# Laying the one-hot blocks of a counting loop column by value, with each key stored twice

## The chip, the core and the metric

The kernel runs on one core of a Trainium2 chip. The core has five engines with instruction streams of their own: TensorE (PE in the profile, with its weight loads shown apart as PEld), VectorE (DVE), ScalarE (ACT), GpSimd (POOL) and SyncE (SP). They share the on-chip memory SBUF and PSUM, the memory that TensorE adds into, and they meet at semaphores. The metric is the time of one execution of the program on the device, in microseconds.

## The reference, cut to what matters

```python
def reference(x, adj, ..., L0_ffn_edge_index):
    x = x + gnn(layernorm(x), adj, ...)           # 32 graphs of 256 nodes, 128 channels
    x = x + ffn(layernorm(x), ..., edge_index)
    return x

def ffn(x, W_gat, att_src, att_dst, ..., edge_index):     # 524288 edges drawn over 32768 nodes, of which 8192 exist
    h = (x_flat @ W_gat).reshape(M, HEADS, NUM_EXPERTS)
    src, dst = edges with a self loop for each node
    e = leaky_relu(a_src[src] + a_dst[dst])
    alpha = softmax of e over the edges of each dst        # segment_max, exp, segment_sum
    agg = segment_sum(h[src] * alpha, dst) + b_gat         # graph attention
    scores = layernorm(agg).mean over heads
    gates = softmax of the two best of four experts
    return sum over experts of gate * (gelu(x @ W1 + b1) @ W2 + b2)
```

An edge whose source or destination lies past the last node is clamped to it. So there are two kinds of edges that count: those whose source is a real node, which are few, and the "far" ones, whose source is the last node. A far edge gives the same value whatever its index, so for these the kernel needs only their number for each destination node. Those numbers are the **far counts**.

## The kernel before, in words

The program is written engine by engine; what an engine does stands in program order, and the engines wait for each other at semaphores. Its stages, by the times of the profile:

1. To about 400 us: the graph network on 32 graphs, and beside it the sort of the edges' keys on VectorE.
2. About 407 to 675 us: the experts' products on TensorE with GELU on ScalarE, while VectorE goes on sorting. From 449 us on GpSimd gathers rows of a table in DRAM: 384 indirect DMAs (line 592, `rows[:, g, c, o, :]`), each for 128 rows, in four parts `g` of 96 gathers. Their order is fixed, and each gather's indices come from SBUF (`idxT`).
3. About 675 to 816 us: the far counts. They are the place of the change.
4. From 816 us on: for each part `g` of 0 to 3, the attention weights, the sums over the gathered rows, the gates and the combination of the experts' outputs. ScalarE begins a part with `by_heads(g)` (line 1053), which waits for that part's 96 gathers.

The far counts work as follows. VectorE has 1064 far keys in each of 128 partitions (`FARCOLS` = 76 blocks of `FB` = 14 columns). A destination index of 13 bits is split into its low 7 bits (`far_lo`, 128 values) and its high 6 bits (`far_hi`, 64 values). For a block of 14 columns VectorE writes two one-hot blocks in bf16 by comparing with a counting pattern (`iota_lo`): `hot_lo` (128 values for each column, line 1433) and `hot_hi` (64 values, line 1435). TensorE then makes one product for each of the 14 columns (line 773, `counts`), with `hot_lo` of that column as the 128x128 weights and `hot_hi` of that column as the 64 moving columns, and all 1064 products add up in one PSUM region `ps_F` of 128x64.

In memory a one-hot block lies value by column: the 14 columns of a value are neighbours, so the 128 values of one column, which one product reads, stand 28 bytes apart.

There are two buffers for each one-hot block. `hot_block(b, k)` on VectorE waits until TensorE has finished block `b - 2` (`hot_used`), and `counts` of block `b` on TensorE waits for VectorE's block `b` (`hot_built`). Blocks 0 and 1 are built at 622 to 625 us, long before TensorE comes to them; the other 74 run in a loop. After the last block VectorE copies the counts out of PSUM (line 1444), checks a total, and the parts of stage 4 begin.

Line 1424 and line 1426 write `far_lo` and `far_hi` from 32-bit integers before block 0. Line 1552 (`hots_of`, in stage 4) writes another one-hot block in bf16, with each key read again and again along the innermost dimension. Line 856 makes the products from it, whose weights of 128 columns and 144 moving columns are each contiguous.

Of the kernel before, what the change touches and what calls it, by code (L numbers as in the profile page):

```python
# [24 lines left out]
P = 128  # L25
# [3 lines left out]
TILES = M // P  # L29
# [6 lines left out]
ROW = 2 * HEADS + HK  # L36
OWN = M // P
# [9 lines left out]
K_REAL, K_FAR = 2048, 1 << 23  # L47
LEVCOLS = (ECOLS // SEG) * KEEP1
FB = 14
SKIP_FAR, FULL_FAR, REST_FAR, FARCOLS = 6, 36, 104, 76 * FB  # L50
# [21 lines left out]
def build(nc, x, adj, eps, W1, b1, rms_w, W2, b2, W_gat, att_src, att_dst, b_gat, ln_g, ln_b,  # L72
# [4 lines left out]
    with ctx:  # L77
        def sb(name, shape, dt=fp32):
            return ctx.enter_context(nc.sbuf_tensor("sb_" + name, shape, dt))
# [44 lines left out]
        def region(at):  # L124

            def take(shape, dt=fp32):
# [9 lines left out]
                if len(shape) > 1:  # L136
# [75 lines left out]

        iota_lo = sb("iota_lo", [P, P, FB], bf16)
        far_lo = sb("far_lo", [P, LEVCOLS], bf16)
        far_hi = sb("far_hi", [P, LEVCOLS], bf16)
        iota_own = sb("iota_own", [P, OWN])
# [58 lines left out]
        half_block = P * FB // 2  # L275
        hot_lo = [late[:, k * half_block:(k + 1) * half_block].bitcast(bf16).rearrange("p (n c) -> p n c", c=FB) for k in range(2)]
        hot_hi = [late[:, (4 + k) * half_block // 2:(5 + k) * half_block // 2].bitcast(bf16).rearrange("p (n c) -> p n c", c=FB)
                  for k in range(2)]
# [5 lines left out]
        by_head = [iota_lo.rearrange("p a b -> p (a b)").bitcast(fp32)[:, k * OWNED:(k + 1) * OWNED] for k in range(2)]  # L284
        slow = [m[:, :].bitcast(fp32)[:, 0:TILES // 2 * ROW].rearrange("p (t c) -> p t c", c=ROW) for m in (far_lo, far_hi)]
        a_dst = sb("a_dst", [P, TILES, HEADS])
# [236 lines left out]
        def _(pool):  # L523
# [11 lines left out]
            pool.memset(st0[:, HEADS:ROW], 0.0).then_inc(s["zero_done"], 1)  # L535
            pool.iota(iota_lo[:, :, :], pattern=[[1, P], [0, FB]], base=0, channel_multiplier=0, allow_small_or_imprecise_dtypes=True).then_inc(s["iotas"], 1)
            pool.iota(iota_own[:, :], pattern=[[1, OWN]], base=0, channel_multiplier=0, allow_small_or_imprecise_dtypes=True).then_inc(s["iotas"], 1)
# [88 lines left out]
        def _(pe):  # L626
# [143 lines left out]
            def counts(b, k, first, end):  # L770
                pe.wait_ge(s["hot_built"], b + 1)
                for c in range(FB):
                    last = nc.tensor.matmul(ps_F, hot_lo[k][:, :, c], hot_hi[k][:, :, c],  # L773
                                            start=(first and c == 0), stop=(end and c == FB - 1))
                last.then_inc(s["hot_used"], 1)
# [329 lines left out]
        def _(dve):  # L1105
# [6 lines left out]
            def plink(ins):  # L1112

                prep_n[0] += 1
                ins.then_inc(s["prep"], 1)
                dve.wait_ge(s["prep"], prep_n[0])
# [306 lines left out]
            dve.wait_ge(s["far_taken"], 1)  # L1423
            plink(V.tensor_copy(far_lo[:, 0:FARCOLS], far_i))
            plink(V.tensor_scalar(far_i, k1, 7, None, ALU.logical_shift_right))
            plink(V.tensor_scalar(far_hi[:, 0:FARCOLS], far_i, -float(K_FAR >> 7), None, ALU.add))

            def hot_block(b, k):  # L1430

                some(dve, s["hot_used"], b - 1, None)
                V.tensor_tensor(hot_lo[k], far_lo[:, bass.ds(b * FB, FB)].unsqueeze(1).to_broadcast([P, P, FB]),  # L1433
                                iota_lo[:, :, :], ALU.is_equal)
                V.tensor_tensor(hot_hi[k], far_hi[:, bass.ds(b * FB, FB)].unsqueeze(1).to_broadcast([P, OWN, FB]),  # L1435
                                iota_lo[:, 0:OWN, :], ALU.is_equal).then_inc(s["hot_built"], 1)

# [350 lines left out]
```

## Time and profile before

| | us |
|---|---|
| median of 3 runs | 1077.13 (1077.02 to 1078.18) |
| the profiled execution | 1078.19 |
| span of its trace, first to last instruction | 1076.4 |

Busy shares of the span, from the page of the profile: PE 71%, DVE 79%, POOL 60%, ACT 42%. No engine is busy throughout, and the stages have different limits, so these shares tell little of what a change in one stage is worth. What has to be read is which wait ends last at the stage's two ends, and who waits for whom inside it.

A row of a timeline has the start in us from the start of the span, the duration in us, the engine, the line, the operation and its tiles, the shape, the count of instructions merged into the row, and in brackets the idle time of that engine before it with what ended it.

### The profile page before, as it was taken

The page shows a single profiled execution, that of the slowest core. Times are in us where ns is not written, and L with a number is a line of the kernel's source. Part 1 is how long each engine was busy: PE and PEld are TensorE (multiplying, and loading weights), DVE is VectorE, ACT ScalarE, POOL GpSimd, SP SyncE. Part 2 cuts the span into 40 slices and gives each one's busy share as a digit, 9 for nine tenths or more (in the row PEclk, how much of TensorE's full clock was granted, in tenths as well). Part 3 has the DMA queues.
Part 4 walks back from the last instruction along what each step waited for, and adds up shares of the span by engine and source line. Part 5 has one row for each costly group of instructions (what it writes and reads, how often), then busy time and mean ns, then how long its engine had stood idle before and what let it go on. Part 6 is the DMA issues. An engine that isn't in the chain of part 4 may idle for free. (4 is left out here: it accounts for less than half of the span.)

```text
span 1076.4 us, 15875 instructions
## 1 busy us (share of the span) xinstructions
PE 760.4 (71%) x4636; PEld 631.3 (59%) x4636; DVE 850.9 (79%) x2684; ACT 454.3 (42%) x1146; POOL 642.0 (60%) x595
## 2 busy tenths in 40 slices
PE   0103788899999969969999999999995303443423
PEld 0102667678888858758888888888883202131123
DVE  7998678858888869997999920788887598989388
ACT  1007877866666546435555555000001303425223
POOL 2003334447777760277777777888888787777500
PEclk9999889989999969989999999655555555566656
DMA  8000111112222112122222220000000202334401
GB/s 250 6 15 25 30 33 48 48 42 59 62 59 62 19 10 44 61 49 72 85 69 68 87 48 9 7 7 6 7 7 9 48 8 59 106 114 137 124 10 40
DMA packets 72794, 55.14 MB, mean 51 GB/s; under 512 B 32534, under 2 KB 65433, under 8 KB 72732
## 3 DMA queue, kind: packets, MB, share of 16 engines
q1 hardware_dynamic: 56204, 48.72, 14.5%
q0 software_dynamic: 16384, 5.54, 6.1%
q8 instruction: 22, 0.36, 0.1%
q14 instruction: 40, 0.33, 0.1%
q10 hardware_dynamic: 144, 0.20, 0.0%
HBM read 36.65 MB, written 17.76 MB: 51 GB/s over the span
## 5 line engine op out<-in xcount | busy, mean ns | idle before, releaser
L592 POOL DMA_INDIRECT sb_arena<-table,sb_arena x384 | 446.9, 1164 | 164.0 <-issue 116.7
L576 POOL DMA_INDIRECT sb_late<-lists,sb_window_at x128 | 128.7, 1006 | 50.3 <-issue 42.0
L773 PE MATMUL ps_four<-sb_late 128*128 128x64 bf16 x1064 | 137.5, 301 | 3.7 <-DVE sb_late L1435 0.3
L1433 DVE TENSOR_TENSOR sb_late<-sb_far_lo,sb_iota_lo 128x1792 bf16<-128x1792 bf16 x76 | 83.0, 1092 | 69.1 <-PE ps_four L773 66.4
L773 PEld LDWEIGHTS ps_four<-sb_late 128*128 128x128 bf16 x1064 | 122.4, 143 | 18.5 <-DVE sb_late L1435 15.6
L746 PE MATMUL ps_four<-sb_we,sb_arena 128*128 128x128 f32 x1024 | 131.3, 281 | 0.0
L746 PEld LDWEIGHTS ps_four<-sb_we,sb_arena 128*128 128x128 f32 x1024 | 119.1, 191 | 14.5 <-issue 14.5
L738 PE MATMUL ps_H<-sb_x2nT,sb_we 128*128 (+1 forms) x512 | 125.5, 390 | 0.7 <-DVE sb_be_parts L1226 0.7
L980 ACT ACTIVATE sb_arena<-ps_H,sb_be_c 128x256 f32<-128x256 f32 x256 | 106.7, 471 | 32.4 <-PE ps_H L738 30.7
L554 POOL TENSOR_TENSOR sb_root<-sb_var,sb_nhalf 128x6 f32<-128x6 f32 x15 | 20.2, 1345 | 154.3 <-DVE sb_var L1297 85.6
L738 PEld LDWEIGHTS ps_H<-sb_x2nT,sb_we 128*128 128x128 f32 x512 | 95.9, 197 | 12.0 <-DVE sb_be_parts L1226 0.8
L893 ACT ACTIVATE sb_arena<-sb_arena,sb_owner_mid 128x368 f32<-128x368 f32 x128 | 76.5, 598 | 52.5 <-DVE sb_arena L1188 49.6
L652 PE MATMUL ps_H<-sb_arena,sb_w 128*128 128x256 f32 x256 | 66.5, 406 | 11.3 <-DVE sb_arena L1349 10.9
L701 PE MATMUL ps_four<-sb_w,sb_arena 128*128 128x128 f32 x512 | 74.0, 304 | 0.0
L701 PEld LDWEIGHTS ps_four<-sb_w,sb_arena 128*128 128x128 f32 x512 | 67.4, 212 | 4.2 <-issue 0.4
L1349 DVE SCALAR_TENSOR_TENSOR sb_arena<-ps_H,sb_b_c,sb_arena 128x256 f32<-128x256 f32 x128 | 53.0, 476 | 15.2 <-ACT sb_arena L934 15.2
L1017 ACT ACT_TABLE_LOAD x1 | 1.3, 1283 | 148.3 <-PE ps_four L817 148.3
L954 ACT ACTIVATE sb_arena<-sb_arena,sb_rms_c 128x256 f32<-128x256 f32 x128 | 54.6, 497 | 19.9 <-DVE sb_arena L1349 19.8
L666 PE MATMUL ps_four<-sb_arena 128*128 128x256 f32 x128 | 37.0, 415 | 34.7 <-POOL sb_arena L558 34.2
L652 PEld LDWEIGHTS ps_H<-sb_arena,sb_w 128*128 128x128 f32 x256 | 49.2, 202 | 19.4 <-issue 12.5
L1148 DVE MATCH_REPLACE8 sb_arena<-sb_late,sb_arena 128x128 f32<-128x128 f32 x224 | 59.2, 276 | 0.0
L967 ACT ACTIVATE sb_arena<-ps_four 128x512 f32<-128x512 f32 x48 | 28.7, 597 | 70.1 <-PE ps_four L746 70.1
(283 smaller groups left out, 1434.2 us busy)
## 6 DMA issues: line engine op xcount, KB each, us to landing
outputs<-sb_arena SPq DMA_DIRECT2D x24, 512.0 KB
sb_arena<-outputs SPq DMA_DIRECT2D x12, 1024.0 KB, 6.3
sb_arena<-in_adj SPq DMA_DIRECT2D x32, 256.0 KB, 2.9
sb_arena<-table,sb_arena POOLq DMA_INDIRECT x384, 2.9
sb_x2nT<-in_L_ffn_edge_index SPq DMA_DIRECT2D x8, 512.0 KB, 7.6
sb_xs<-in_x SPq DMA_DIRECT2D x32, 128.0 KB
out_x<-sb_xs SPq DMA_DIRECT2D x12, 256.0 KB, 2.6
sb_late<-lists,sb_window_at POOLq DMA_INDIRECT x128
```

The source lines that it names most:

```text
L576: pool.indirect_dma_start(bk.bitcast(i32)[:, p * WINDOW:(p + 1) * WINDOW], None, lists, bass.IndirectOffsetOnAxis(ap=window_at[:, p:p + 1] ...
L592: pool.indirect_dma_start(rows[:, g, c, o, :], None, table[0:M, :], bass.IndirectOffsetOnAxis(ap=idxT[:, at:at + 1], axis=0), bounds_check ...
L652: last = nc.tensor.matmul(ps_H[:, q, c, :], w1[:, c * P:(c + 1) * P], aggT[:, q, :], start=True, stop=True)
L701: last = nc.tensor.matmul(ps_O[:, nt, :], ss[:, q, c, nt * P:(nt + 1) * P], w2[:, c, :], start=False, stop=(nt == 1 and c == HC - 1))
L738: last = nc.tensor.matmul(halfH[e][:, c * GROUP:(c + 1) * GROUP], we1[:, e, c * P:(c + 1) * P], x2nT[:, bass.ds(g * GROUP, GROUP)], start= ...
L746: last = nc.tensor.matmul(obank[k][:, (j // 2) * D:(j // 2 + 1) * D], hh[1 - p][:, j, k * P:(k + 1) * P], we2[:, j, :], start=False, stop= ...
L773: last = nc.tensor.matmul(ps_F, hot_lo[k][:, :, c], hot_hi[k][:, :, c], start=(first and c == 0), stop=(end and c == FB - 1))
L893: nc.scalar.activation(sign_out, owner, ACT.Sign, bias=owner_mid[:, o:o + 1], scale=2.0, accum_out=above[:, o:o + 1]).then_inc(s["above_co ...
L954: last = nc.scalar.activation(ss[:, p, c, :], uu[:, p, c, :], ACT.Silu, scale=rms_c[:, c:c + 1])
L980: last = nc.scalar.activation(hh[p][:, 2 * e + c, :], halfH[e][:, c * GROUP:(c + 1) * GROUP], ACT.Gelu, bias=be1_c[:, 2 * e + c:2 * e + c ...
L1148: V.match_replace(x_, o[:, 8 * n:8 * n + 8], x_, 0.0).then_inc(s["sorted_"], 1)
L1433: V.tensor_tensor(hot_lo[k], far_lo[:, bass.ds(b * FB, FB)].unsqueeze(1).to_broadcast([P, P, FB]), iota_lo[:, :, :], ALU.is_equal)
```

## The change

The two one-hot blocks are laid column by value: `hot_lo` is now [14 columns, 128 values] and `hot_hi` [14 columns, 64 values], so that the 128 or 64 elements that one product reads are neighbours. The counting pattern `iota_lo` is laid in the same way.

VectorE's comparison has to read one key for 128 (or 64) neighbouring outputs now. Each far key is stored twice (`far_lo` and `far_hi` are [1064, 2]), and the key operand of a comparison is read as 14 keys, each of them 64 (or 32) times as a pair of two neighbours. The comparisons keep their number of elements, 1792 and 896. Lines 1424 and 1426, which store the keys, write 2128 elements each in place of 1064.

The instructions of each engine are the same in kind, number and order as before, and so are all waits. Only the access patterns differ, and the length of the two lines that store the keys.

```diff
-        iota_lo = sb("iota_lo", [P, P, FB], bf16)
-        far_lo = sb("far_lo", [P, LEVCOLS], bf16)
-        far_hi = sb("far_hi", [P, LEVCOLS], bf16)
+        iota_lo = sb("iota_lo", [P, FB, P], bf16)
+        far_lo = sb("far_lo", [P, FARCOLS, 2], bf16)
+        far_hi = sb("far_hi", [P, FARCOLS, 2], bf16)
...
-        hot_lo = [late[:, k * half_block:(k + 1) * half_block].bitcast(bf16).rearrange("p (n c) -> p n c", c=FB) for k in range(2)]
+        hot_lo = [late[:, k * half_block:(k + 1) * half_block].bitcast(bf16).rearrange("p (c n) -> p c n", c=FB) for k in range(2)]
...
-            pool.iota(iota_lo[:, :, :], pattern=[[1, P], [0, FB]], ...)
+            pool.iota(iota_lo[:, :, :], pattern=[[0, FB], [1, P]], ...)
...
-                    last = nc.tensor.matmul(ps_F, hot_lo[k][:, :, c], hot_hi[k][:, :, c],
+                    last = nc.tensor.matmul(ps_F, hot_lo[k][:, c, :], hot_hi[k][:, c, :],
...
-            plink(V.tensor_copy(far_lo[:, 0:FARCOLS], far_i))
+            plink(V.tensor_copy(far_lo[:, :, :], far_i.unsqueeze(2).to_broadcast([P, FARCOLS, 2])))
             plink(V.tensor_scalar(far_i, k1, 7, None, ALU.logical_shift_right))
-            plink(V.tensor_scalar(far_hi[:, 0:FARCOLS], far_i, -float(K_FAR >> 7), None, ALU.add))
+            plink(V.tensor_scalar(far_hi[:, :, :], far_i.unsqueeze(2).to_broadcast([P, FARCOLS, 2]), -float(K_FAR >> 7), None, ALU.add))
...
             def hot_block(b, k):
                 some(dve, s["hot_used"], b - 1, None)
-                V.tensor_tensor(hot_lo[k], far_lo[:, bass.ds(b * FB, FB)].unsqueeze(1).to_broadcast([P, P, FB]),
-                                iota_lo[:, :, :], ALU.is_equal)
-                V.tensor_tensor(hot_hi[k], far_hi[:, bass.ds(b * FB, FB)].unsqueeze(1).to_broadcast([P, OWN, FB]),
-                                iota_lo[:, 0:OWN, :], ALU.is_equal).then_inc(s["hot_built"], 1)
+                for hot_k, far_k2, n in ((hot_lo[k], far_lo, P), (hot_hi[k], far_hi, OWN)):
+                    last = V.tensor_tensor(hot_k.rearrange("p c (m two) -> p c m two", two=2),
+                                           far_k2[:, bass.ds(b * FB, FB), :].unsqueeze(2).to_broadcast([P, FB, n // 2, 2]),
+                                           iota_lo[:, :, 0:n].rearrange("p c (m two) -> p c m two", two=2), ALU.is_equal)
+                last.then_inc(s["hot_built"], 1)
```

## Rows read from the trace of the kernel before

**Rows 1.** Waits, 810 to 1077 us: who waited for whom, us in total, times, longest.
```profile
ACT sb_iota_lo L1053 <- DMA sb_arena<-table,sb_arena: 14.8, 1, 14.8
```

**Rows 2.** Timeline of ScalarE from 986 us, around that wait.
```profile
986.63 14.10 ACT L1045 ACTIVATE sb_arena<-sb_arena,sb_gates 128x128 f32<-128x128 f32 x48
1015.54 2.21 ACT L1053 ACTIVATE sb_iota_lo<-sb_arena 128x384 f32<-128x384 f32 x2 [14.81 <-DMA sb_arena<-table,sb_arena]
```

**Rows 3.** The gathers' line: min/median/max ns of one, first and last start.
```profile
L592 POOL DMA_INDIRECT sb_arena<-table,sb_arena x384: 991/997/3104, 449.4 to 1012.1; - x192
```

**Rows 4.** Timeline, three blocks of the counts loop on VectorE, TensorE and GpSimd.
```profile
680.96 1.09 DVE L1433 TENSOR_TENSOR sb_late<-sb_far_lo,sb_iota_lo 128x1792 bf16<-128x1792 bf16 x1 [0.40 <-PE ps_four L773]
681.20 1.73 POOL L592 DMA_INDIRECT sb_arena<-table,sb_arena  x1 [0.30 <-issue]
681.97 0.62 DVE L1435 TENSOR_TENSOR sb_late<-sb_far_hi,sb_iota_lo 128x896 bf16<-128x896 bf16 x1
...
682.65 1.09 DVE L1433 TENSOR_TENSOR sb_late<-sb_far_lo,sb_iota_lo 128x1792 bf16<-128x1792 bf16 x1
682.65 2.49 PE L773 MATMUL ps_four<-sb_late 128*128 128x64 bf16 x19 [0.16 <-DVE sb_late L1435]
683.23 1.37 POOL L592 DMA_INDIRECT sb_arena<-table,sb_arena  x1 [0.30 <-issue]
683.65 0.62 DVE L1435 TENSOR_TENSOR sb_late<-sb_far_hi,sb_iota_lo 128x896 bf16<-128x896 bf16 x1
684.69 1.09 DVE L1433 TENSOR_TENSOR sb_late<-sb_far_lo,sb_iota_lo 128x1792 bf16<-128x1792 bf16 x1 [0.41 <-PE ps_four L773]
```

**Rows 5.** Timeline, the start of the counts.
```profile
675.24 3.53 PE L773 MATMUL ps_four<-sb_late 128*128 128x64 bf16 x28
...
677.25 1.09 DVE L1433 TENSOR_TENSOR sb_late<-sb_far_lo,sb_iota_lo 128x1792 bf16<-128x1792 bf16 x1 [52.28 <-PE ps_four L773]
```

**Rows 6.** Stretches: PE, PEld, DVE, ACT, POOL busy us (instructions), granted clock, DMA.
```profile
675.00:816.00 141.00, 137.34 (x1067) 122.48 (x1066) 120.39 (x148) 0.60 (x1) 117.79 (x77) 0.52 0.07 7
...
675.10:677.00 1.90, 1.90 (x18) 1.90 (x18) 0.00 (x0) 0.60 (x1) 1.60 (x2) 1.00 0.11 11
...
800.00:814.00 14.00, 13.98 (x109) 12.23 (x108) 12.41 (x16) 0.00 (x0) 11.67 (x8) 0.50 0.07 8
```

**Rows 7.** The loop's lines: min/median/max ns of one, first and last start.
```profile
L1433 DVE TENSOR_TENSOR sb_late<-sb_far_lo,sb_iota_lo x76: 1085/1092/1095, 621.8 to 812.8; 128x1792 bf16<-128x1792 bf16 x76
...
L1435 DVE TENSOR_TENSOR sb_late<-sb_far_hi,sb_iota_lo x76: 616/617/621, 622.8 to 813.8; 128x896 bf16<-128x896 bf16 x76
...
L773 PE MATMUL ps_four<-sb_late x1064: 279/300/325, 675.2 to 816.1; 128*128 128x64 bf16 x178
```

**Rows 8.** Products with contiguous operands: timelines at both clocks, and their line.
```profile
849.30 3.04 PE L856 MATMUL ps_H<-sb_late,sb_arena 128*128 128x144 bf16 x24 [8.86 <-DVE sb_late L1597]
...
849.40:853.70 4.30, 4.30 (x38) 4.30 (x38) 2.33 (x4) 0.00 (x0) 3.39 (x4) 0.50 0.11 10
...
854.01 0.47 PEld L856 LDWEIGHTS ps_four<-sb_late,sb_arena 128*128 128x128 bf16 x7
...
854.10:854.60 0.50, 0.50 (x10) 0.39 (x7) 0.14 (x1) 0.00 (x0) 0.35 (x1) 1.00 0.03 3
...
L856 PEld LDWEIGHTS ps_four<-sb_late,sb_arena x96: 97/147/148, 852.0 to 1041.8; 128*128 128x128 bf16 x96
L856 PE MATMUL ps_four<-sb_late,sb_arena x96: 225/324/325, 852.1 to 1041.8; 128*128 128x144 bf16 x96
```

**Rows 9.** VectorE with short or repeated rows, and a gather beside line 1552.
```profile
L1552 DVE TENSOR_TENSOR sb_arena<-sb_arena,sb_w x24: 1210/1217/1229, 824.4 to 994.1; 128x1024 bf16<-128x1024 bf16 x24
...
L1608 DVE TENSOR_REDUCE sb_late<-ps_H 64x144 f32<-64x432 f32 x8 | 4.8, 602 | 2.0 <-PE ps_H L856 1.9
...
826.81 1.97 POOL L592 DMA_INDIRECT sb_arena<-table,sb_arena  x1 [0.30 <-issue]
```

**Rows 10.** Timeline, the keys' low bits stored for the counts.
```profile
619.56 0.71 DVE L1424 CAST sb_far_lo<-sb_late 128x1064 bf16<-128x1064 int32 x1
```

More of the change, by code:

```diff
@@ L275, in build @@
         half_block = P * FB // 2
-        hot_lo = [late[:, k * half_block:(k + 1) * half_block].bitcast(bf16).rearrange("p (n c) -> p n c", c=FB) for k in range(2)]
-        hot_hi = [late[:, (4 + k) * half_block // 2:(5 + k) * half_block // 2].bitcast(bf16).rearrange("p (n c) -> p n c", c=FB)
+        hot_lo = [late[:, k * half_block:(k + 1) * half_block].bitcast(bf16).rearrange("p (c n) -> p c n", c=FB) for k in range(2)]
+        hot_hi = [late[:, (4 + k) * half_block // 2:(5 + k) * half_block // 2].bitcast(bf16).rearrange("p (c n) -> p c n", c=FB)
                   for k in range(2)]
@@ L284, in build @@
         by_head = [iota_lo.rearrange("p a b -> p (a b)").bitcast(fp32)[:, k * OWNED:(k + 1) * OWNED] for k in range(2)]
-        slow = [m[:, :].bitcast(fp32)[:, 0:TILES // 2 * ROW].rearrange("p (t c) -> p t c", c=ROW) for m in (far_lo, far_hi)]
+        slow = [m.rearrange("p n two -> p (n two)").bitcast(fp32)[:, 0:TILES // 2 * ROW].rearrange("p (t c) -> p t c", c=ROW) for m in (far_lo, far_hi)]
         a_dst = sb("a_dst", [P, TILES, HEADS])
@@ L535, in _ @@
             pool.memset(st0[:, HEADS:ROW], 0.0).then_inc(s["zero_done"], 1)
-            pool.iota(iota_lo[:, :, :], pattern=[[1, P], [0, FB]], base=0, channel_multiplier=0, allow_small_or_imprecise_dtypes=True).then_inc(s["iotas"], 1)
+            pool.iota(iota_lo[:, :, :], pattern=[[0, FB], [1, P]], base=0, channel_multiplier=0, allow_small_or_imprecise_dtypes=True).then_inc(s["iotas"], 1)
             pool.iota(iota_own[:, :], pattern=[[1, OWN]], base=0, channel_multiplier=0, allow_small_or_imprecise_dtypes=True).then_inc(s["iotas"], 1)
```

## The prediction

> **What bounds the kernel now.** I read the waits of the last stage first, since a saving counts only if it reaches the wait that ends last there. ScalarE's step by_heads of the fourth part waits 14.81 us for a DMA of the gathers, the only long wait on a DMA in that stage [rows 1]. The timeline shows the order: ScalarE was free at 986.63 + 14.10 = 1000.73 us, and the step starts at 1015.54 [rows 2]. So the fourth part, and with it the end, hangs on GpSimd's 384 gathers. The chain of VectorE, ScalarE and TensorE that comes out of the far counts has 14.8 us in hand there. A saving that reaches this chain alone is worth nothing.
>
> Next I read what paces the gathers. One takes 0.997 us in the median [rows 3], and with 0.30 us between two [rows 4] that is 1.30 us. In the counts they take 1.37 and 1.73 us. Each ends 0.33 us after the end of a block on VectorE: the comparison that starts at 681.97 ends at 682.59 and the gather at 682.93; the one that starts at 683.65 ends at 684.27 and the gather at 684.60 [rows 4]. So VectorE's comparisons hold a gather up, it gets through in the gap between two blocks, and a gap of 0.06 us (682.59 to 682.65) is enough. That is one gather per block: 77 gathers stand in the 141 us of 74 looped blocks, some free at the edges [rows 6]. The block pace is (812.80 − 677.25) / 73 = 1.857 us [rows 5, 7]. So **the pace of the counts' blocks is also the pace of the gathers**, and each block costs GpSimd 1.857 − 1.30 = 0.56 us.
>
> Last, what sets the block pace. VectorE's own pace without a wait is 682.65 − 680.96 = 1.69 us, TensorE's 14 products at 0.120 us ((3.53 − 0.30) / 27) are 1.68 us [rows 4, 5, 7]. Neither gives 1.857; the ring does. With two buffers, a block is built in 1.69 us from its start on VectorE to its first product (680.96 to 682.65), and TensorE gives the buffer back 2.04 us later (682.65 to 684.69) [rows 4]. Two blocks go round at once, so the pace is (1.69 + 2.04) / 2 = 1.865, as measured. Both engines wait a little, for each other.
>
> **The change part by part.** *TensorE.* Products from the strided blocks come every 0.120 us at the full clock, 2.4 GHz (granted 1.00 at 675.1 to 677), and every (2.49 − 0.30) / 18 = 0.122 us a little after 680 us; the clock was 0.50, or 1.2 GHz, in the late counts [rows 4 to 6]. A doubled clock changes nothing, so the strides limit them. The nearest contiguous products, line 856, come every 0.12 us at 0.50 for 144 moving columns, which is 0.83 ns a column, and at 1.00 every (0.47 − 0.097) / 6 = 0.062 us, half as much [rows 8]. They follow the clock. The new products have 64 moving columns and 128 of weights; with the longer operand setting the spacing, it is 128 × 0.83 = 0.107 us at 0.50. Bounds: 0.120 us, line 856's own spacing, and 0.062 us if the clock is at 1.00. I take 0.107, since the clock stood at 0.50 through this loop and the loop does the same products per block. One product also lasts less: 0.324 − 80 × 0.83 ns = 0.257 us for 0.300 now [rows 7, 8]. TensorE's leg of the ring shrinks by 13 × (0.121 − 0.107) + 0.043 = 0.22, to 1.82 us.
>
> *VectorE.* A comparison's time per element is (1092 − 617) / 896 = 0.53 ns now [rows 7], two elements a tick, with key rows of 14 elements. Line 1552, whose innermost row is one key repeated, takes 1217 ns for 1024, twice as much per element [rows 9]. The new key operand lies between the two: a pair of neighbours, read again and again. No row here has such a pair. What speaks for the fast rate: it is kept already with an operand that jumps back every 14 elements, and a reduction over rows of 3 elements keeps one element a tick (602 ns for 432) [rows 9], so a new row is not itself what costs. I take 0 change. Ends: a gain is excluded, since the count of elements is the same and the loop is already at two a tick; the loss goes to 1.06 ns per element, 0.53 × 2688 = 1.42 us per block.
>
> *The ring after.* (1.69 + 1.82) / 2 = 1.755 us, still over VectorE's own 1.69. That is 0.10 us less per block, times 74 blocks = 7.5 us, on the chain **and**, through the gaps, on GpSimd. One gather per block still holds: from one end to the next a gather needs 1.30 us, less than a block.
>
> *The edges.* The first 14 products run at the full clock, so VectorE's third block starts about 0.9 us earlier than 677.25 [rows 5]; the last block's products end 0.2 us sooner. Both go to the chain alone, whose 14.8 us cover them: for GpSimd the held stretch is moved, not shortened. Price 0.
>
> *The keys stored twice.* Lines 1424 and 1426 take 0.71 us each [rows 10] and write 1064 elements more: 0.56 us more each at 0.53 ns, 1.1 us each at 1.06. VectorE's wait of 52.28 us right after covers that [rows 5]; without this cover it would be on the chain. A gather can be held up beside them, between 0 and 1.1 us in all at the fast rate; I take 0.5. The counting pattern is written early, once, as long as before: 0.
>
> *Sum.* GpSimd's last gather, and so the fourth part, comes 7.5 − 0.5 = 7.0 us earlier. The chain comes 8.6 us earlier, so it still waits for the gathers. The trace's execution took 1078.19 us (span 1076.4 and 1.8 around it), 1.06 above the median; 7.0 less is 1071.2 for it, and **1070.1** against the median.
>
> **The rivals.** *1. The ring opens fully.* If the products come every 0.062 us, TensorE's leg falls under 1.3 us and VectorE's 1.69 paces the loop: 74 × (1.857 − 1.69) = 12.4, less 0.5: **1065.2**. For it: no row shows what the clock does with contiguous products in this loop, and line 856 got 1.00 back within its batch [rows 8]. Against it: the loop stood at 0.50 with the same products [rows 6]. Chance 0.12. The Trainium skill, "TensorE: Matmul & The Clock Gate", section "Weight-path perf modes — Fast Weight Load (FWL) and DoubleRow", says that weights of 128 columns that are not fp32 load faster, about 2× as measured, and by that it would be this rival's time at either clock. Line 856 meets that condition, and its loads last 147 ns at 0.50 and 97 at 1.00 [rows 8]: the 50 ns between are 128 columns at 0.83 and 0.42 ns, one per tick, so no fast load shows here.
>
> *2. Nothing at the end.* Either the products stay at 0.120 us (the ring goes to 1.84, worth 1.2 us, and the casts take half of it), or the gathers don't follow the blocks, and the chain's gain runs into the 14.8 us. **1077**. For it: TensorE and VectorE are each nearly at their own pace already. Against it: the gather ends follow the block ends to 0.01 us [rows 4]. Chance 0.13. The Trainium skill, "SBUF — State Buffer", section "Who interferes with whom", says that a probe saw tensor_copy stall DMAs from GpSimd "but `tensor_tensor` and `tensor_reduce` not". By that rule the gathers would go at 1.30 us through these comparisons, and the end would stay at 1077. The trace differs: 1.37 and 1.73 us beside a tensor_tensor, against 0.997 [rows 3, 4].
>
> *3. Slower: VectorE falls to one element a tick* on the pair. A block costs 1.69 + 1.42 = 3.11 us, above any leg of TensorE, so the loop grows by 74 × 1.25 = 93 us. Then the chain comes last: 1000.73 + 93 = 1093.5 against 1015.54, 78 us later: **1155**. The gathers don't limit that: they come every 1.97 + 0.30 us beside such an operation [rows 9], some 27 more of them in the longer loop. It decides as soon as the two comparisons together grow by over 0.2 us, twice the 0.10 that a block gains. For it: line 1552's rate. Chance 0.13.
>
> **How the numbers follow.** Forecast 0.62, rivals 0.12, 0.13 and 0.13. A measurement of this kernel can tell some 0.2%, 2.2 us, from no change. Faster: forecast and rival 1, 0.74. Within 0.2%: rival 2, 0.13. Slower: rival 3, 0.13. The range goes from 1064.5, rival 1 with casts that cost nothing, to 1077.0, the middle of rival 2; it leaves out rival 3 and half of rival 2, just under 0.2.
>
> **What would show it.** The comparisons must stay at 1092 and 617 ns; at 2040 and 1090 it is rival 3. Products must come 0.107 us apart at a granted 0.50. The loop's pace must be 1.75 us, with one gather per block, and the gathers must last some 0.1 us less each in it. ScalarE's wait for the gathers must still be there, some 13 us. If the pace falls and that wait grows by as much, the gathers didn't follow; if the wait is gone, GpSimd gained more than I think. I am wrong first if the pair is not read at two elements a tick, then if the ring is not what paces the loop.

## The result and the profile after

The changed kernel takes **1052.2 us** in the median (1051.22 to 1052.87), the kernel before 1077.56 beside it (1077.02 to 1078.18). The ratio is 0.9757 [0.9742, 0.9772]. The gain is 25.4 us; the prediction had 7.0, and the time lies below its range. The profiled execution after has a span of 1050.9 us.

The end first. Timeline of ScalarE after; it answers to [rows 2]:

```profile
960.33 14.11 ACT L1045 ACTIVATE sb_arena<-sb_arena,sb_gates 128x128 f32<-128x128 f32 x48
989.98 2.21 ACT L1053 ACTIVATE sb_iota_lo<-sb_arena 128x384 f32<-128x384 f32 x2 [15.54 <-DMA sb_arena<-table,sb_arena]
```

by_heads of the fourth part starts at 989.98 in place of 1015.54, which is 25.56 us earlier. ScalarE still waits for the gathers, 15.54 us now and 14.81 before. The gathers still bind, and they came that much sooner.

The lines of the gathers and of the counts loop after, which answer to [rows 3, 7] (min/median/max ns of one, first and last start):

```profile
L592 POOL DMA_INDIRECT sb_arena<-table,sb_arena x384: 992/997/3107, 450.2 to 987.3; - x192
...
L1434 DVE TENSOR_TENSOR sb_late<-sb_far_lo,sb_iota_lo x76: 1071/1074/1093, 623.5 to 788.7; 128x1792 bf16<-128x1792 bf16 x76
L1434 DVE TENSOR_TENSOR sb_late<-sb_far_hi,sb_iota_lo x76: 606/608/617, 624.5 to 789.7; 128x896 bf16<-128x896 bf16 x76
...
L773 PEld LDWEIGHTS ps_four<-sb_late x1064: 96/132/133, 675.6 to 791.0; 128*128 128x128 bf16 x178
L773 PE MATMUL ps_four<-sb_late x1064: 192/242/243, 675.7 to 791.1; 128*128 128x64 bf16 x178
```

The comparisons keep their rate, (1074 − 608) / 896 = 0.52 ns an element, and last 1074 and 608 ns for 1092 and 617. From the third block to the last, the loop takes (788.7 − 676.48) / 73 = 1.537 us a block (676.48 is in the second fence below), where before it took 1.857. So 74 blocks give 74 × 0.32 = 23.7 of the 25.4 us. Of the other 1.7, some 0.8 lies behind the gathers: the last one starts 1012.1 − 987.3 = 24.8 us earlier, the step that waits for it 25.6. The rest I did not take apart.

One block of the loop on the timeline after; it answers to [rows 4]:

```profile
691.86 1.08 DVE L1434 TENSOR_TENSOR sb_late<-sb_far_lo,sb_iota_lo 128x1792 bf16<-128x1792 bf16 x1
691.99 0.77 PEld L773 LDWEIGHTS ps_four<-sb_late 128*128 128x128 bf16 x14 [0.76 <-DVE sb_late L1434]
692.00 0.93 PE L773 MATMUL ps_four<-sb_late 128*128 128x64 bf16 x14 [0.61 <-DVE sb_late L1434]
692.58 1.23 POOL L592 DMA_INDIRECT sb_arena<-table,sb_arena  x1 [0.30 <-issue]
692.86 0.61 DVE L1434 TENSOR_TENSOR sb_late<-sb_far_hi,sb_iota_lo 128x896 bf16<-128x896 bf16 x1
693.40 1.08 DVE L1434 TENSOR_TENSOR sb_late<-sb_far_lo,sb_iota_lo 128x1792 bf16<-128x1792 bf16 x1
```

Three things are to be seen. The block's 14 products take 0.93 us, so one comes every (0.93 − 0.242) / 13 = 0.053 us; before it was 0.121. TensorE now waits for VectorE in every block (0.61 us), and no comparison has a bracket, so VectorE waits for nothing: it paces the loop at 693.40 − 691.86 = 1.54 us. And each comparison starts before the last one's recorded end (692.86 against 692.94, 693.40 against 693.47). One gather still passes per block. It ends at 693.81, 0.95 us after the start of the comparison that follows the one it started in (692.86). The gathers in [rows 4] do the same: 681.97 to 682.93 and 683.65 to 684.60, 0.96 and 0.95 us. One that isn't held lasts 1.00. So a gather waits only for the comparison in which it starts, and passes when the next one begins. In every trace of this document that ran such comparisons, nearly all gathers that start in one with another right behind it end 0.93 to 0.97 us after that other's start.

The start of the counts after, answering to [rows 5], and two stretches (PE, PEld, DVE, ACT, POOL busy us with instructions, granted clock, DMA), answering to [rows 6]:

```profile
675.73 0.98 PE L773 MATMUL ps_four<-sb_late 128*128 128x64 bf16 x28
...
676.48 1.09 DVE L1434 TENSOR_TENSOR sb_late<-sb_far_lo,sb_iota_lo 128x1792 bf16<-128x1792 bf16 x1 [49.79 <-PE ps_four L773]
```

```profile
675.10:677.00 1.90, 1.61 (x36) 1.48 (x34) 0.52 (x1) 0.60 (x1) 1.29 (x3) 1.00 0.08 8
...
690.00:790.00 100.00, 60.34 (x910) 50.08 (x910) 100.00 (x131) 0.00 (x0) 80.19 (x66) 0.50 0.09 8
```

At the granted clock of 1.00 (2.4 GHz) the products come every (0.98 − 0.193) / 27 = 0.029 us (0.193 us is how long one lasts there), at 0.50 (1.2 GHz) every 0.053. Before, they came every 0.12 us at either level. VectorE is busy for all of the 100 us, TensorE for 60.

### The profile page after: what moved, and what is told of

The parts are those of the page before. It is cut to its first block and busy times, and to the rows that moved or that the text cites. A ratio compares the mean times of both kernels' runs of the same rounds, so it can differ in the third digit from the quotient of the medians.

```text
span 1050.9 us, 15875 instructions
## 1 busy us (share of the span) xinstructions
PE 683.5 (65%) x4636; PEld 558.9 (53%) x4636; DVE 846.0 (81%) x2684; ACT 454.0 (43%) x1146; POOL 612.7 (58%) x595
## 5 line engine op out<-in xcount | busy, mean ns | idle before, releaser
L592 POOL DMA_INDIRECT sb_arena<-table,sb_arena x384 | 421.4, 1097 | 165.4 <-issue 116.7
L773 PE MATMUL ps_four<-sb_late 128*128 128x64 bf16 x1064 | 69.0, 239 | 46.6 <-DVE sb_late L1434 46.6
L773 PEld LDWEIGHTS ps_four<-sb_late 128*128 128x128 bf16 x1064 | 57.4, 127 | 58.2 <-DVE sb_late L1434 58.2
L701 PE MATMUL ps_four<-sb_w,sb_arena 128*128 128x128 f32 x512 | 71.1, 296 | 0.0
L701 PEld LDWEIGHTS ps_four<-sb_w,sb_arena 128*128 128x128 f32 x512 | 64.7, 205 | 4.0
L652 PEld LDWEIGHTS ps_H<-sb_arena,sb_w 128*128 128x128 f32 x256 | 49.3, 203 | 19.7 <-issue 12.9
```

The lines of the kernel that those rows point to most:

```text
L592: pool.indirect_dma_start(rows[:, g, c, o, :], None, table[0:M, :], bass.IndirectOffsetOnAxis(ap=idxT[:, at:at + 1], axis=0), bounds_check ...
L652: last = nc.tensor.matmul(ps_H[:, q, c, :], w1[:, c * P:(c + 1) * P], aggT[:, q, :], start=True, stop=True)
L701: last = nc.tensor.matmul(ps_O[:, nt, :], ss[:, q, c, nt * P:(nt + 1) * P], w2[:, c, :], start=False, stop=(nt == 1 and c == HC - 1))
L773: last = nc.tensor.matmul(ps_F, hot_lo[k][:, c, :], hot_hi[k][:, c, :], start=(first and c == 0), stop=(end and c == FB - 1))
```

## The experiments

Most of these kernels ran once, and the kernel before, run beside them, took 1074.7 to 1081.1 us. So a single time is read to some 3 us, a pace or a spacing to its last digit, since it repeats in every block. The code cuts show the edit in the terms of the changed kernel or of the kernel before; patterns and key stores that go with a layout are left out.

### Which operand's stride was dear

**Weights alone contiguous.** The moving blocks stay as they were before.

```diff
-matmul(ps_F, hot_lo[k][:, c, :], hot_hi[k][:, c, :],
+matmul(ps_F, hot_lo[k][:, c, :], hot_hi[k][:, :, c],   # moving columns 28 bytes apart
```

> Only the weights of the counts' products (hot_lo) are laid column by value; the 64 moving columns (hot_hi) stay 28 bytes apart as before. In the changed kernel the products came 0.053 us apart at a granted clock of 0.50, in the kernel before 0.12. Theory: the strided weights were the limit; then the products come 0.053 to 0.06 us apart here too, VectorE paces the loop at 1.54 us per block, and the time is that of the changed kernel, 1052. Rival: the strided moving columns were the limit; then products stay at 0.12 us, the pace is about 1.86 and the time 1077. If both count, the spacing lies between and VectorE still paces the loop wherever it is under about 0.09.

**Moving columns alone contiguous.**

```diff
-matmul(ps_F, hot_lo[k][:, c, :], hot_hi[k][:, c, :],
+matmul(ps_F, hot_lo[k][:, :, c], hot_hi[k][:, c, :],   # weights' columns 28 bytes apart
```

> The mirror image: only the moving columns (hot_hi) are laid column by value, the weights (hot_lo) stay strided. Theory (strided weights are the limit): products stay at 0.12 us, pace 1.86 us per block, time 1077. Rival (strided moving columns are the limit): products at 0.053 to 0.06 us, pace 1.54, time 1052.

Measured: 1071.46 us with only the weights contiguous, 1054.05 with only the moving columns. TensorE's timeline at the start of the counts and some 16 us later, first the weights alone, then the moving columns alone:

```profile
674.72 2.99 PE L775 MATMUL ps_four<-sb_late 128*128 128x64 bf16 x24
...
692.55 1.69 PE L775 MATMUL ps_four<-sb_late 128*128 128x64 bf16 x13 [0.20 <-DVE sb_late L1439]
```

```profile
677.86 1.84 PE L775 MATMUL ps_four<-sb_late 128*128 128x64 bf16 x28
...
691.46 1.05 PE L775 MATMUL ps_four<-sb_late 128*128 128x64 bf16 x14 [0.48 <-DVE sb_late L1438]
```

With the weights alone contiguous, and so with strided moving columns, a product comes every (2.99 − 0.297) / 23 = 0.117 us at the start, where the clock stood at 1.00, and every (1.69 − 0.297) / 12 = 0.116 us later, at 0.50. So 64 columns cost 1.83 ns each, whatever the clock. With strided weights it is (1.84 − 0.247) / 27 = 0.059 us at 1.00 and (1.05 − 0.247) / 13 = 0.062 at 0.50: 128 columns at 0.47 ns each, again whatever the clock. I had held the weights to be the limit, since they have twice the columns. That fell: nearly the whole of the old 0.12 us was the moving operand's stride. (With the weights alone a block takes 1.825 us, which is worth 74 × 0.032 = 2.4 us; the time is 5.9 us below that of the kernel before beside it, and the other 3.5 are about what a single time leaves open.)

**How far apart is too far.** Two layouts between: the moving columns 4 bytes apart (two blocks' columns interleaved), then 14 bytes (seven).

```diff
-hot_hi = [late[...].rearrange("p (c n) -> p c n", c=FB)
+hot_hi = [late[...].rearrange("p (c n two) -> p c n two", n=OWN, two=2)
...
-hot_hi[k][:, c, :]
+hot_hi[k][:, c // 2, :, c % 2]
```

> The changed kernel, but the moving columns of a product lie 4 bytes apart (two blocks' columns interleaved) in place of 2; the kernel before had 28 bytes. The weights stay contiguous. VectorE compares pairs of neighbouring keys there, without a second copy. First theory (any stride but 2 bytes drops the moving operand to the rate that the 28 byte stride showed, 0.118 us for 64 columns at either clock): products 0.118 us apart, a block 1.83 us, about 1070 us. Rival (the cost goes with the distance, as where more than one column lies in what is fetched at once): products at 0.053 to 0.065 us at clock 0.50, a block 1.54 us, 1052 us.

> The changed kernel with the moving columns 14 bytes apart (seven blocks' columns interleaved); 4 bytes gave 0.053 us a product at clock 0.50, 28 bytes 0.118 at either clock. Theory (the price is for each fetch of a new stretch of memory that serves fewer than two columns; the Trainium skill, "SBUF — State Buffer", names 16 bytes as the stretch and two hits as what is needed): at 14 bytes seven columns of eight begin a new 16 bytes, so the products stay near the slow rate, 0.10 to 0.118 us apart, and a block takes 1.70 to 1.85 us. Rival (the price grows evenly with the distance): between the two, 0.053 + 10/24 x 0.065 = 0.080 us, and the block stays with VectorE at 1.54 us, or a tenth over where its rows of seven cost it a half-used tick. The product spacing decides; the end follows the pace, 1052 to 1070 us.

TensorE's timeline with 4 bytes, then with 14:

```profile
678.46 1.00 PE L775 MATMUL ps_four<-sb_late 128*128 128x64 bf16 x28
...
691.70 0.93 PE L775 MATMUL ps_four<-sb_late 128*128 128x64 bf16 x14 [0.61 <-DVE sb_late L1440]
```

```profile
674.34 2.91 PE L775 MATMUL ps_four<-sb_late 128*128 128x64 bf16 x27
...
689.95 1.58 PE L775 MATMUL ps_four<-sb_late 128*128 128x64 bf16 x14
```

At 4 bytes the stride costs nothing: (1.00 − 0.19) / 27 = 0.030 us at clock 1.00 and 0.053 at 0.50, and the loop's pace is 1.54 us. (Its time, 1057.29 us, is 5 above the changed kernel's; its first gather already started 2.6 us later, and the rest I can't place.) At 14 bytes a product takes (2.91 − 0.281) / 26 = 0.101 us at 1.00 and (1.58 − 0.281) / 13 = 0.100 at 0.50, some seven eighths of 28 bytes' 0.117, and the clock does not matter; the pace is 1.75 us and the time 1067.48. That is the spacing of the second expectation's theory, a price for each new stretch of memory that the columns begin; a price that grows evenly with the distance would have given 0.080. The Trainium skill, "Advanced Engine Details and Errata", section "SBUF Cachelines", says that lines are 16 bytes and that at least two hits on a line are needed to hide the memory's latency. By that rule 4 bytes are free and 28 bytes pay for every column; at 14 bytes seven columns in eight begin a new line. The three spacings agree. No run measures the length of a line by itself.

### What paced the loop before, and what paces it now

The kernel before, with fewer products in a block: 7 of 14, which leaves out half of the counts, and 11 of 14, which leaves out three in fourteen. Both also raise the bound on the checked total, so that the missing counts start no other work.

```diff
-                for c in range(FB):
+                for c in range(0, FB, 2):      # the other kernel: range(11)
```

> The kernel before with its old layout, but only 7 of each block's 14 products made (half of the counts are left out). TensorE's leg falls to about 6 x 0.12 + 0.4 = 1.1 us, so the ring is (1.69 + 1.1) / 2 = 1.4 us at most and VectorE's own pace shows. Theory (the 1.69 us that I took for VectorE's own pace holds a short wait for the buffer; its own is what the unrolled blocks show, 1.545 us): 1.545 to 1.56 us a block with the old layout's 1092 and 617 ns comparisons, and 74 x 0.30 = 22 us off the end, 1053 to 1056 us. Rival (1.69 us is VectorE's own in the old layout, and the new layout's comparisons are what made it 1.54): 1.69 us a block, 1063 to 1066 us.

> The kernel before with its old layout, but only 11 of each block's 14 products made (3 in 14 of the counts are left out). VectorE's own pace is 1.54 us, TensorE's products are 11 x 0.121 = 1.33 us. Theory (with two buffers the two legs together, halved, set the pace as long as that is more than either engine's own): TensorE's leg is 2.04 - 3 x 0.121 = 1.68 us, VectorE's 1.67, so a block is 1.675 us, 74 x 0.18 = 13.5 us less on the end than before, 1062 to 1064 us. Rival (the slower engine alone, with what lies between its own blocks, sets the pace): 1.54 us a block and 1052 to 1054 us.

Measured: 1053.12 and 1062.50 us. VectorE in the loop with 7 products, then with 11:

```profile
691.28 1.08 DVE L1433 TENSOR_TENSOR sb_late<-sb_far_lo,sb_iota_lo 128x1792 bf16<-128x1792 bf16 x1
...
692.82 1.08 DVE L1433 TENSOR_TENSOR sb_late<-sb_far_lo,sb_iota_lo 128x1792 bf16<-128x1792 bf16 x1
...
694.35 1.08 DVE L1433 TENSOR_TENSOR sb_late<-sb_far_lo,sb_iota_lo 128x1792 bf16<-128x1792 bf16 x1
```

```profile
691.00 1.09 DVE L1433 TENSOR_TENSOR sb_late<-sb_far_lo,sb_iota_lo 128x1792 bf16<-128x1792 bf16 x1
...
692.79 1.09 DVE L1433 TENSOR_TENSOR sb_late<-sb_far_lo,sb_iota_lo 128x1792 bf16<-128x1792 bf16 x1 [0.16 <-PE ps_four L773]
...
694.36 1.09 DVE L1433 TENSOR_TENSOR sb_late<-sb_far_lo,sb_iota_lo 128x1792 bf16<-128x1792 bf16 x1
```

With 7 products the old layout runs at 1.538 us a block, the same as the new one. So **VectorE's own pace is 1.54 us in both layouts**, and the 1.69 that I read in [rows 4] was not its own. The kernel before shows the true value itself, in its first two blocks, which wait for no buffer:

```profile
621.80 1.09 DVE L1433 TENSOR_TENSOR sb_late<-sb_far_lo,sb_iota_lo 128x1792 bf16<-128x1792 bf16 x1
622.81 0.62 DVE L1435 TENSOR_TENSOR sb_late<-sb_far_hi,sb_iota_lo 128x896 bf16<-128x896 bf16 x1
623.35 1.08 DVE L1433 TENSOR_TENSOR sb_late<-sb_far_lo,sb_iota_lo 128x1792 bf16<-128x1792 bf16 x1
```

That is 1.55 us, and the block at 623.35 starts 0.08 us before its neighbour's recorded end. In [rows 4] the block at 682.65 starts 0.06 us after it. The step between, 0.14 us, was a wait for the buffer, too short for the view to print a bracket. The row of 11 products shows the same: 1.79 us with a bracket, 1.57 without one.

With 11 products neither engine needs more than 1.54 us (11 × 0.121 = 1.33 on TensorE), and yet the mean is 1.681 against the ring's 1.675. So the two legs, halved, do pace the loop while that is longer than either engine's own time. The 14 bytes show it once more: a block that doesn't wait takes VectorE 1.61 us there (the comparison for `hot_hi` lasts 0.68), the products take 14 × 0.101 = 1.41, and the pace is 1.75.

**Every product twice.** I meant this to lengthen TensorE's leg in the changed kernel.

```diff
-                for c in range(FB):
-                    last = nc.tensor.matmul(ps_F, hot_lo[k][:, c, :], hot_hi[k][:, c, :],
+                for c in range(2 * FB):
+                    last = nc.tensor.matmul(ps_F, hot_lo[k][:, c % FB, :], hot_hi[k][:, c % FB, :],
```

> The changed kernel, with each of a block's 14 products made twice into the same counts (28 a block, the counts halved when they are taken). VectorE's part of a block stays at 1.54 us; TensorE's own 28 products are 28 x 0.053 = 1.48 us, so each engine alone would still hold 1.54 us a block. Theory (the ring of two buffers sets the pace whenever the two legs together are longer than two blocks): TensorE's leg grows from 1.09 to 27 x 0.053 + 0.40 = 1.83 us, and the pace is (1.67 + 1.83) / 2 = 1.75 us, so some 74 x 0.21 = 16 us on the stage, and, with one gather per block still, on the end: 1066 to 1069 us. Rival (the slower engine alone sets the pace): 1.54 us a block and 1052 us.

Measured: 1052.85 us and 1.538 us a block. The rival's number came, but not for its reason. A block's products on the timeline, and the stretch as above:

```profile
692.47 0.99 PE L773 MATMUL ps_four<-sb_late 128*128 128x64 bf16 x28 [0.55 <-DVE sb_late L1434]
```

```profile
690.00:790.00 100.00, 64.41 (x1829) 56.72 (x1826) 99.28 (x130) 0.00 (x0) 80.19 (x66) 1.00 0.08 8
```

The granted clock stayed at 1.00 through the loop, where the changed kernel has 0.50. The 28 products came every 0.030 us and took 0.99 us, hardly longer than 14 do at 0.50 (0.93). TensorE's leg hardly grew, so this run says nothing on the ring.

### The stored pair

Each key is read once for every value, by a stride of 0 along the innermost dimension, and the pair is left unread.

```diff
-   far_k2[:, bass.ds(b * FB, FB), :].unsqueeze(2).to_broadcast([P, FB, n // 2, 2]),
+   far_k2[:, bass.ds(b * FB, FB), 0].unsqueeze(2).to_broadcast([P, FB, n]),
```

> The changed kernel's layout, but the comparisons read one key over and over (a stride of 0 along the innermost dimension) in place of the stored pair; the second copy of each key is still made and left unread. Theory (the pair is what keeps VectorE at two elements a tick): the comparisons take about twice as long, near 2.05 and 1.10 us in place of 1.074 and 0.608, a block is 3.0 to 3.1 us, the counts end 74 x 1.5 = 110 us later. Gathers then are no longer held by VectorE's two-a-tick reads, at about 1.0 us each they run ahead of the blocks (two or three a block), ScalarE stops waiting for them, and the end follows the counts: about 1050 + 110 less the 9 us that VectorE's chain has in hand in stage 4, so 1145 to 1160 us. Rival (a repeated key costs VectorE nothing): 1.54 us a block, 1052 us. Second rival (gathers still go one a block at the longer pace): by the gathers, 1050 + 74 x 1.5 = 1160 us or more.

Measured: 1157.31 us. A block with one gather on the timeline:

```profile
690.68 2.02 DVE L1434 TENSOR_TENSOR sb_late<-sb_far_lo,sb_iota_lo 128x1792 bf16<-128x1792 bf16 x1
690.93 2.63 POOL L592 DMA_INDIRECT sb_arena<-table,sb_arena  x1 [0.30 <-issue]
692.62 1.08 DVE L1434 TENSOR_TENSOR sb_late<-sb_far_hi,sb_iota_lo 128x896 bf16<-128x896 bf16 x1
693.62 2.02 DVE L1434 TENSOR_TENSOR sb_late<-sb_far_lo,sb_iota_lo 128x1792 bf16<-128x1792 bf16 x1
```

The comparisons take 2014 and 1081 ns at the median, nearly twice as long. That is (2014 − 1081) / 896 = 1.04 ns an element in place of 0.52: the pair is what keeps the fast rate, and it is worth 105 us. The part of the theory on the gathers fell. I had tied their being held to the fast rate. At half that rate they still pass one per block, 2.63 us each, ScalarE still waits for them (15.97 us), and the end follows them: 1052 + 74 × (2.938 − 1.538) = 1156 us. These comparisons hold the gathers up at either rate. The gather shown starts in the long comparison and ends 0.94 us after the next one starts (692.62 to 693.56), before that block is done.

### Shorter blocks

Blocks of 12 columns and of 10, each with 1,080 keys in place of 1,064 so that the blocks come out even.

```diff
-FB = 14
+FB = 12                                        # the other kernel: 10
-SKIP_FAR, FULL_FAR, REST_FAR, FARCOLS = 6, 36, 104, 76 * FB
+SKIP_FAR, FULL_FAR, REST_FAR, FARCOLS = 6, 36, 120, 90 * FB      # 108 * FB
```

> The changed kernel with blocks of 12 columns in place of 14, and 1080 keys in place of 1064 (90 blocks for 76). Theory: VectorE paces the loop (0.521 ns per element and 0.135 us per block, so 1.335 us per block), one gather gets through at the end of each block as long as a block is longer than a gather's own 1.30 us, and the end hangs on the gathers. A gather is then held up by 0.035 us instead of 0.235, so the gathers end some 14 us earlier; VectorE's loop itself gets about 4 us longer, which eats the 15.5 us that its chain has in hand, so the chain comes last by some 3 us: time about 1041 (1037 to 1044). Rival: the end hangs on VectorE's loop, not on the gathers: about 4 us slower than the changed kernel, 1056.

> The same 1080 keys in blocks of 10 columns (108 blocks). Theory: a block takes 0.521 x 1920 + 0.135 = 1.135 to 1.18 us, shorter than a gather's own 1.30 us, so a gather misses every other block's end and comes only every 2.3 us: some 21 gathers fewer in the loop, the gathers end about 35 us later, time about 1085 (1075 to 1095), although VectorE's loop grows by only some 11 us. Rival: a gather loses time in proportion to VectorE's busy time, or the loop alone counts: 1052 to 1063.

Measured: 12 columns 1048.25 us (1046.56 to 1050.18), ratio to before 0.9722 [0.9687, 0.9757]; 10 columns 1063.24 us. With 12, a block takes 1.338 us, and 87 gathers stand in the 87 blocks of the loop from its third block on. That is nearly the free pace of a gather (1.00 + 0.30 us), so the comparisons cost the gathers next to nothing any more. With 10, a block takes 1.138 us, too short: 70 gathers in 105 blocks, two in every three, one per 1.71 us, so they are slower than with 14. Two gathers with 10 columns, each with the comparison that lets it through:

```profile
690.78 1.24 POOL L592 DMA_INDIRECT sb_arena<-table,sb_arena  x1 [0.30 <-issue]
691.07 0.82 DVE L1434 TENSOR_TENSOR sb_late<-sb_far_lo,sb_iota_lo 128x1280 bf16<-128x1280 bf16 x1
...
692.32 1.57 POOL L592 DMA_INDIRECT sb_arena<-table,sb_arena  x1 [0.30 <-issue]
...
692.94 0.48 DVE L1434 TENSOR_TENSOR sb_late<-sb_far_hi,sb_iota_lo 128x640 bf16<-128x640 bf16 x1
```

They end 0.95 us after 691.07 and after 692.94. That accounts for all three block sizes: a gather is done 0.95 us after it got through, and the next one starts 0.30 us later and is held until the comparison then running gives way. With 14 columns that costs 0.23 us, with 12 0.03. With 10 it costs 0.24 and 0.57 in turn, and three blocks go by for two gathers. ScalarE's step with 10 columns, with 12, and VectorE's first marks of the fourth part with 12:

```profile
1000.49 2.21 ACT L1053 ACTIVATE sb_iota_lo<-sb_arena 128x384 f32<-128x384 f32 x2 [19.43 <-DMA sb_arena<-table,sb_arena]
```

```profile
981.50 2.19 ACT L1053 ACTIVATE sb_iota_lo<-sb_arena 128x384 f32<-128x384 f32 x2
...
985.99 4.28 DVE L1712 SCALAR_TENSOR_TENSOR sb_xs<-sb_arena,sb_gates,sb_xs 128x128 f32<-128x128 f32 x16
990.19 0.55 DVE L1567 TENSOR_TENSOR sb_arena<-ps_H,sb_arena 128x384 f32<-128x384 f32 x1
```

With 12 columns ScalarE's step has no wait. by_heads comes 8.5 us sooner than after, but VectorE reaches the marks only at 990.19, straight from its own work, against 992.29 in the changed kernel. There it waited 9.09 us for them (its row stands with the next experiment). So the gathers' gain ran into VectorE's chain through stage 4 (which at its end also waits for ScalarE and TensorE). Of the gain 2.1 us were left at the marks and 4 in the medians, and the intervals of the two ratios overlap; that 12 columns are faster than 14 is likely, not shown. VectorE's chain was the next bound.

### VectorE's chain in stage 4

The comparisons of stage 4 (hots_of) read each owner's low bits from stored pairs as well: first with blocks of 12, then in the changed kernel with its blocks of 14.

```diff
+slink(V.tensor_copy(dlo2, dloT.unsqueeze(2).to_broadcast([P, OWNED, 2])))
...
-   dloT[:, c * P + BATCH * k:c * P + BATCH * (k + 1)].unsqueeze(2).to_broadcast([P, BATCH, OWN]),
+   dlo2[:, c * P + BATCH * k:c * P + BATCH * (k + 1), :].unsqueeze(2).to_broadcast([P, BATCH, OWN // 2, 2]),
```

> The blocks of 12 columns (1,080 keys in 90 blocks), and the owner comparisons of stage 4 also read each owner's low bits as a stored pair. Theory (with blocks of 12 the gathers run at their free pace, 1.33 us each, and VectorE's chain through stage 4 is the bound: its last value sums end at 990.27 us while the gathers' last start is at 976.65): 48 comparisons fall from 1.17 to about 0.62 us, 25 us of VectorE's work, of which the end can use about 7 before the gathers bind again: by_heads(3) near 981, the first marks of the last part near 983.5 in place of 990.19, so 1041 to 1043 us against 1048. Rival (the comparisons sit beside other waits of stage 4, or at two elements a tick they hold the gathers so that these come later): 1046 to 1050 us.

> The changed kernel (blocks of 14) with only the owner comparisons of stage 4 reading stored pairs, the pairs lying behind what stage 3 still uses of the far keys' tiles. Theory (the gathers bind the changed kernel's end, and VectorE's chain has 9.09 us in hand at the wait before the last part's first marks): 25 us of VectorE's work taken out of stage 4 gains nothing, 1049 to 1053 us, with by_heads(3) still near 990 and ScalarE's wait for its gathers longer, some 20 us or more. Rival (VectorE's chain binds in the changed kernel as it does with blocks of 12): 10 us or so less, near 1041 us.

Measured: blocks of 12 with pairs **1039.88 us** (1038.21 to 1042.12), ratio to before 0.9646 [0.9618, 0.9674], the fastest of all; blocks of 14 with pairs 1049.08. (The first expectation counts 48 comparisons. There are 24, so VectorE saves 24 × (1.219 − 0.683) = 12.9 us.) Rows of the first kernel: the comparisons, ScalarE's step, and the marks on VectorE:

```profile
L1555 DVE TENSOR_TENSOR sb_arena<-sb_dlo,sb_w x24: 681/683/692, 800.9 to 960.3; 128x1024 bf16<-128x1024 bf16 x24
```

```profile
969.53 2.19 ACT L1054 ACTIVATE sb_iota_lo<-sb_arena 128x384 f32<-128x384 f32 x2
...
978.22 0.55 DVE L1569 TENSOR_TENSOR sb_arena<-ps_H,sb_arena 128x384 f32<-128x384 f32 x1
```

Rows of the second, and the row of the changed kernel that answers to its last:

```profile
986.42 2.21 ACT L1053 ACTIVATE sb_iota_lo<-sb_arena 128x384 f32<-128x384 f32 x2 [18.10 <-DMA sb_arena<-table,sb_arena]
...
988.73 0.56 DVE L1570 TENSOR_TENSOR sb_arena<-ps_H,sb_arena 128x384 f32<-128x384 f32 x1 [11.73 <-PE ps_H L841]
```

```profile
992.29 0.56 DVE L1567 TENSOR_TENSOR sb_arena<-ps_H,sb_arena 128x384 f32<-128x384 f32 x1 [9.09 <-PE ps_H L841]
```

With blocks of 14 the pairs gain 3 us, not the 10 of the rival: the gathers bind there, ScalarE's wait only grows to 18.10 us. A single time doesn't show 3 us, but the trace has the step 3.56 us earlier and the gathers' last start moved from 987.3 to 983.7; shorter comparisons hold them for less time. With blocks of 12 the pairs gain 8.4 us (1048.25 − 1039.88), the theory's 5 to 7 and a little more; the marks still follow VectorE's own work without a wait, so its chain is still the bound there, and not the gathers as I had expected. (The two traces are 12.0 us apart at the marks, the medians 8.4.)

## Why the prediction was wrong

**What held.** The end hangs on the gathers, one passes per block, and the block pace is theirs too: 74 × 0.32 us of pace came out at the end. The pair keeps the fast rate. Single keys came out at rival 3's time (1157 against 1155), but that is luck: I had worked it out by the chain and said that the gathers don't limit it, and the end followed the gathers. The ring paced the loop before. VectorE's long wait (now 49.79 us) covers the casts; they last 1.27 us each, as priced at the fast rate. The gathers beside them lose more than the 0.5 us I took: two last 2.08 and 1.75 us, before 1.51 and 1.19, so 1.1 us more.

**First step that failed: the spacing of the products.** I took 0.107 us at clock 0.50, "with the longer operand setting the spacing", and a lower bound of 0.062. It measured 0.053, under both bounds. Line 856 was misread: its 0.83 ns per column belongs to 144 moving columns, and its 128 weights set nothing. By moving columns alone the term would have been 64 × 0.83 = 0.053 us. TensorE's leg fell to some 1.10 us, not 1.82: 0.93 of products and, as in [rows 4], 2.04 − 13 × 0.121 − 0.300 = 0.17 until VectorE has the buffer. VectorE's leg is some 1.67 us: 1.61 from a block's start to its end (691.86 to 693.47) and 0.06 to its first product. The ring is then an estimated (1.67 + 1.10) / 2 = 1.39 us, under VectorE's own 1.54. The sentence on the Trainium skill's fast weight load ("TensorE: Matmul & The Clock Gate", section "Weight-path perf modes — Fast Weight Load (FWL) and DoubleRow") fell with it. I concluded that none shows, because a load lasts 147 and 97 ns. But how long one load lasts is not how often one can start: 128 columns go in every 53 ns at 1.2 GHz, 64 ticks, so two columns a tick at least, which agrees with the Trainium skill's measured 2×. So does the strided weights' 0.47 ns a column, a quarter of the moving operand's 1.83: by the Trainium skill's same section the weights are read in four chunks at once.

**Second step that failed: "VectorE's own pace without a wait is 1.69".** It is 1.54. With the first error mended and this one left, the sum is rival 1, 1065.2 us. The missing 0.15 us in each of 74 blocks, 11 us, is most of why the result lies even below rival 1. Rival 1 was right in its kind, that the ring opens fully and VectorE is left as the pace; it had both the chance (0.12) and the size too small.

**A smaller one: that a gather gets through in the gap between two blocks.** After the change there is no gap, comparisons overlap in the records by 0.07 us, and the gather gets through all the same. Nor is it the end of a block: what lets it through is the start of the next comparison, within a block or behind it. That it ended 0.33 us after a block's end in [rows 4] was chance: the comparison of 0.62 us that let it through was a block's last, and 0.95 − 0.62 = 0.33. With blocks of 1.54 or 1.75 us either reading gives one gather per block, so the error cost the forecast nothing; with 10 columns it decides. The Trainium skill, "SBUF — State Buffer", section "Who interferes with whom", also says that a VectorE instruction with two inputs in SBUF contends with a GpSimd instruction that reads it. I had weighed only the section's sentence on a probe, against which the trace stands. This other rule agrees with what these comparisons do in all runs here, the one with single keys too; that the shared port is the cause, no run shows by itself.

## What to carry to other kernels

Read an operand's stride before its length: a product whose moving columns lie 14 or 28 bytes apart came no faster than every 0.10 to 0.12 us at either clock, while 2 or 4 bytes followed the clock (0.053 and 0.03 us). Take an engine's own pace from blocks that can't wait, such as a loop's unrolled head, since a wait of 0.14 us prints no bracket. And where one engine's operations hold another's transfers up, the size of a block is a setting of its own: a gather that isn't held comes every 1.30 us, so blocks of 1.34 us let one through per block nearly for free, and at 1.14 us two came in three blocks.

## What the runs showed of the hardware that I had not expected

- A strided moving operand costs 1.83 ns a column at 28 bytes and takes no notice of the clock; strided weights cost 0.47 ns a column. Four bytes cost nothing, 14 bytes seven eighths of 28.
- More work on TensorE did not cost time: with 28 products in each block of 1.54 us the granted clock stayed at 1.00 through the loop, with 14 it was 0.50 from some 680 us on. The busy time in the 100 us was nearly the same, 64.4 and 60.3 us.
- A gather is held only by the comparison in which it starts, at the fast rate and at half of it, and ends 0.95 us after the next one's start. So one passes per block of 1.54 us and of 2.94 us (1.23 and 2.63 us a gather), and two in three blocks of 1.138 us.
